# One stream of tile loads moved from SyncE's DMA queue to GpSimd's, in a fused state-space and attention layer

## The chip, the cores and the metric

The kernel runs on one core of one Trainium2 chip. The metric is the device time of one execution in microseconds (us). A difference under about 0.3% is what the spread of repeated runs of this kernel can hide.

## The reference, cut to what matters

A layer adds the results of two branches to its input `x` (4 batches, 1024 tokens, 128 features). The second branch is multi-head attention with a mixture of experts behind it. The first is a selective scan (Mamba), and the change lies in its loads:

```
xz = x @ W_in;  x_branch, z_branch = split(xz)
x_conv = silu(conv(x_branch))                      # 256 channels
dt, Bm, Cm = ... x_conv @ W_x ...                  # 16 states
h = exp(dt * A) * h + (dt * x_conv) * Bm           # step over 1024 tokens
y = sum_over_states(h * Cm)
out = ((y + x_conv * D_param) * silu(z_branch)) @ W_out
...
attn = softmax(q @ k.T / sqrt(8)) @ v              # 16 heads
```

In the kernel `u` is the product dt * x_conv, one row of 1024 tokens for each channel.

## The kernel before, in words

The program goes through stages one after the other, with a barrier between them: `project` (projections, convolution, `dt` and `u`, all stored to scratch in DRAM), `find_shifts` (row maxima for the softmax), `main_loop`, `merge`, `route` and `experts`. Only `main_loop` is changed.

`main_loop` does two things at once in 8 iterations of 16 tiles, 128 tiles in all. One is the attention of 8 heads: TensorE makes scores (L873), ScalarE takes their exponential (L858), TensorE multiplies by the values (L886). The other is the scan. A tile n holds 8 channels by 16 states on the 128 partitions, 1024 tokens long. For a tile

- SyncE loads `dt` (L757, `spread_dt`) and `u` (L751, `spread_u`): 8 rows of 4 KB, each repeated for 16 states, so 128 rows of 4 KB or 512 KB each. There are three buffers of each (`SPREAD` = 3).
- ScalarE makes the decay `exp(dt * rate)` in PSUM (L850), once every four exponentials of scores. There is one `decay` buffer, so decay n+1 waits for scan n.
- GpSimd multiplies `u` by the row of B into one of six `state` buffers (L836, `RING` = 6). This product needs `u` of the tile loaded, and the buffer's last user (tile n-6) summed by TensorE.
- VectorE scans (L921) with decay and product, then multiplies by C (L928). TensorE sums over states for two tiles together (L900).

All loads of this stage go through SyncE's one queue in program order, each held by a wait of its own: `dt` of tile n+3 waits until decay n is done (`decay_done`), `u` of tile n+3 until product n is done (`ub_done`). Between them, at fixed tiles, stand larger pieces: `stacks` (L563, L570, L745) loads the next heads' keys and queries twice per iteration, `values` the values, `gates` (L772) inputs of the last multiply, `heads_stored` (L738) stores. At the start of the stage the loads of tiles 0 to 2 stand ahead of those of `d_cols` (L789), for which VectorE waits before its first scan. GpSimd also copies values twice an iteration (`spread_v`, L822) and sets pads (L825, L826).

Of the kernel before, what the change touches and what calls it, by code (L numbers as in the profile page):

```python
# [19 lines left out]
BATCH, SEQ, D = 4, 1024, 128  # L20
# [5 lines left out]
STATE, TAPS, RANK = 16, 4, 64  # L26
CPT = P // STATE
# [532 lines left out]
def load_stacks(eng, scratch, i, g, q_stack, k_stack, loaded, pads_set=None):  # L560

    def load_k(r):
        eng.dma_start(k_stack[r * PARTS * DK:(r + 1) * PARTS * DK],  # L563
                      scratch.k[i, g].rearrange("j d h n -> d j (h n)")).then_inc(loaded, 16)

    for r in range(PARTS - 1):
        load_k(r)
    if pads_set is not None:
        eng.wait_ge(pads_set, 2)
    eng.dma_start(q_stack[0:QKROWS],  # L570
                  scratch.q[i, g].rearrange("r d h n -> (r d) (h n)").unsqueeze(1).to_broadcast([PARTS * DK, PARTS, GROUP * SEQ])
                  ).then_inc(loaded, 16)
    load_k(PARTS - 1)
# [105 lines left out]
def main_loop(nc, io, scratch, ident, a_rates, q_stack, k_stack, stack_loaded, y_gated):  # L679
# [3 lines left out]
    with ExitStack() as ctx:  # L683
        sb, ps, sem = allocators(nc, ctx, "main")
        RING, SPREAD, PROBS = 6, 3, 3
# [5 lines left out]
        u = [sb(f"u{i}", [P, SEQ]) for i in range(SPREAD)]  # L691
# [16 lines left out]
        u_loaded, dt_loaded = ([sem(f"{n}{i}") for i in range(SPREAD)] for n in ("u_loaded", "dt_loaded"))  # L708
        gate_loaded, sum_stored = ([sem(f"{n}{i}") for i in range(2)] for n in ("gate_loaded", "sum_stored"))
        score_ready, exp_done, prob_used, sum_copied = (sem(n) for n in ("score_ready", "exp_done", "prob_used", "sum_copied"))  # L710
        decay_done, ub_done, scan_done, hc_done, pair_summed = (
            sem(n) for n in ("decay_done", "ub_done", "scan_done", "hc_done", "pair_summed"))
# [10 lines left out]
        ALL_TILES, ALL_SUBS, ALL_EXPS = ITERS * TILES_I, ITERS * SUBS_I, ITERS * EXPS  # L723
        block = ctx.enter_context(nc.Block())

        def channels(n):

            k = n % TPSUB
            return n // TILES_I, n % TILES_I // TPSUB * SUB_CH + k % 2 * 32 + k // 2 * CPT

        @block.sync
        def _(sp):
            def heads_stored(p):

                i, g, c = p // PASSES, p % PASSES // N_HALF, p % N_HALF
                sp.wait_ge(sum_copied, p + 1)
                for h in range(GROUP):
                    sp.dma_start(scratch.heads[i * SLOTS + g, h, :, c * HALF:(c + 1) * HALF],  # L738
                                 head_sum[p % 2][h * VCOL:h * VCOL + DK + 1]).then_inc(sum_stored[p % 2], 16)

            def stacks(i, g):
                if i:
                    sp.wait_ge(prob_used, i * STEPS if g else i * STEPS - STEPS // SLOTS)
                    load_stacks(sp, scratch, i, g, q_stack[g], k_stack[g], stack_loaded[g])
                sp.dma_start(q_stack[g][QKROWS:QKROWS + SHIFT_PARTS], scratch.shift[:, i, g]).then_inc(stack_loaded[g], 16)  # L745

            def spread_u(n):
                i, ch = channels(n)
                if n >= SPREAD:
                    sp.wait_ge(ub_done, n - SPREAD + 1)  # L750
                sp.dma_start(u[n % SPREAD][:], scratch.u[i, ch:ch + CPT].unsqueeze(0).to_broadcast([STATE, CPT, SEQ])).then_inc(u_loaded[n % SPREAD], 16)  # L751

            def spread_dt(n):
                i, ch = channels(n)
                if n >= SPREAD:
                    sp.wait_ge(decay_done, n - SPREAD + 1)
                sp.dma_start(dt[n % SPREAD][:], scratch.dt[i, ch:ch + CPT].unsqueeze(0).to_broadcast([STATE, CPT, SEQ])).then_inc(dt_loaded[n % SPREAD], 16)  # L757

            def spread_bc(b):
                if b >= 2:  # L760
                    sp.wait_ge(hc_done, (b - 1) * HALVES * TILES_I)
                for rows, at in ((b_rows, 0), (c_rows, STATE)):
                    sp.dma_start(rows[b % 2][:], scratch.bc[HALVES * b, at:at + STATE].unsqueeze(1).to_broadcast([STATE, CPT, SEQ])
                                 ).then_inc(bc_loaded, 16)

            def gates(s):
                i, ch = s // SUBS_I, s % SUBS_I * SUB_CH
                if s >= 2:
                    sp.wait_ge(y_done, s - 1)
                for dst, src in ((xc, scratch.xconv), (zg, scratch.zgate)):  # L770
                    for c in range(N_HALF):
                        sp.dma_start(dst[s % 2][c * SUB_CH:(c + 1) * SUB_CH], src[i, ch:ch + SUB_CH, c * HALF:(c + 1) * HALF]).then_inc(gate_loaded[s % 2], 16)  # L772

            def values(i):
                if i:
                    sp.wait_ge(v_spread, SLOTS * i)
                sp.dma_start(v_rows[:], scratch.v[:, i]).then_inc(v_loaded, 16)

            stacks(0, 0)
            values(0)  # L780
            spread_dt(0)
            spread_bc(0)
            spread_u(0)
            for n in range(1, SPREAD):
                spread_dt(n)
                spread_u(n)
            stacks(0, 1)
            for c in range(N_HALF):
                sp.dma_start(d_cols[c * SUB_CH:(c + 1) * SUB_CH], io["L0_attn_D_param"].rearrange("(q p) -> p q", p=SUB_CH),  # L789
                             allow_slow_non_contiguous=True).then_inc(d_loaded, 16)  # L790
            gates(0)
            gates(1)
            for n in range(ALL_TILES):
                i, at = n // TILES_I, n % TILES_I
                if n + SPREAD < ALL_TILES:
                    spread_dt(n + SPREAD)
                    spread_u(n + SPREAD)
                if at == 1 and i:
                    stacks(i, 1)
                    heads_stored(i * PASSES - 1)  # L800
                if at == 2 and i % HALVES == 0 and i // HALVES + 1 < BATCH:
                    spread_bc(i // HALVES + 1)
                if at == 3 and i + 1 < ITERS:
                    values(i + 1)
                if at % (TILES_I // PASSES) == 1 and at > 1:
                    heads_stored(i * PASSES + at // (TILES_I // PASSES) - 1)
                if at == TILES_I // 2 + 2 and i + 1 < ITERS:
                    stacks(i + 1, 0)
                if at % TPSUB == 3 and n > TPSUB and n // TPSUB + 1 < ALL_SUBS:
                    gates(n // TPSUB + 1)  # L810
            heads_stored(ITERS * PASSES - 1)
            for i in range(2):
                sp.wait_ge(sum_stored[i], 16 * GROUP * ITERS * PASSES // 2)

        @block.gpsimd
        def _(pool):
            def spread_v(i, g):
                if g == 0:
                    pool.wait_ge(v_loaded, 16 * (i + 1))
                if i:  # L820
                    pool.wait_ge(prob_used, (i - 1) * STEPS + (g + 1) * STEPS // SLOTS)
                pool.tensor_copy(v_cols[g][:, :, :, 0:DK], v_rows[:, :, g * GROUP:(g + 1) * GROUP, :]).then_inc(v_spread, 1)  # L822

            for g in range(SLOTS):
                pool.memset(v_cols[g][:, :, :, DK + 1:VCOL], 0.0).then_inc(pads_set, 1)  # L825
                pool.memset(v_cols[g][:, :, :, DK:DK + 1], 1.0).then_inc(pads_set, 1)  # L826
            for n in range(ALL_TILES):
                i, at = n // TILES_I, n % TILES_I
                if n == 0:
                    spread_v(0, 0)  # L830
                pool.wait_ge(u_loaded[n % SPREAD], 16 * (n // SPREAD + 1))
                if n % (HALVES * TILES_I) == 0:
                    pool.wait_ge(bc_loaded, 32 * (i // HALVES + 1))
                if n >= RING:
                    pool.wait_ge(pair_summed, (n - RING) // 2 + 1)
                pool.tensor_tensor(state[n % RING][:], u[n % SPREAD][:], b_rows[i // HALVES % 2][:], ALU.mult).then_inc(ub_done, 1)  # L836
                if at == 2:
                    spread_v(i, 1)
                if at == TILES_I // 2 + 4 and i + 1 < ITERS:
                    spread_v(i + 1, 0)  # L840
# [668 lines left out]
```

## Time and profile before

| what | value |
|---|---|
| median of 3 runs | 1502.79 us (1500.82 to 1504.8) |
| the profiled execution | 1493.53 us |
| its span, first to last instruction | 1491.8 us |
| busy share of the span | PE 81%, VectorE 73%, ScalarE 71%, GpSimd 29% |
| SyncE's queue q1 | 236.62 MB, 61.7% of 16 DMA engines |
| GpSimd's queue q0 (indirect transfers of `experts`) | 4.20 MB, 1.0% |

The busy shares are means over all stages. Slices of the span are 37.3 us each; `main_loop` lies from slice 14 to slice 33. The queue called q1 is SyncE's, q10 ScalarE's and q0 GpSimd's.

### The profile page before, as it was taken

To read this page: it belongs to the slowest core of one execution; us is meant where nothing else is said; L and a number is where in the kernel's file an instruction comes from. 1 tells how busy PE (TensorE), PEld (TensorE's weight loads), DVE (VectorE), ACT (ScalarE), POOL (GpSimd) and SP (SyncE) were. 2 spreads that over 40 slices of the span, in tenths; PEclk is the share of its full clock that TensorE was granted. 3 is DMA by queue.
4 is the path that set the end of the run, shared out by engine and by line. 5 is a ranking of instruction groups with operands and counts; after the bars stand their busy time and mean duration, and the time that the engine had idled before them with its cause. 6 is when DMAs were issued, how large, how long until landed. Compare 5 with 4: busy or idle time off the path is not lost. (4 is left out here: it accounts for less than half of the span.)

```text
span 1491.8 us, 19927 instructions
## 1 busy us (share of the span) xinstructions
PE 1207.3 (81%) x6200; PEld 402.4 (27%) x6201; DVE 1094.6 (73%) x1993; ACT 1052.7 (71%) x1355; POOL 430.5 (29%) x243
## 2 busy tenths in 40 slices
PE   3688499999999298988788988889888886943992
PEld 1333122222222011111111111111111115933991
DVE  6888499999999277787577876778877772761442
ACT  3667399999999299898788987889888880011230
POOL 0012200000000234554344544344464430107044
PEclk9888555555555589999999999999999996856996
DMA  5369831111110699999999999999999949102233
GB/s 158 113 214 294 270 75 43 40 35 33 43 44 22 164 248 229 245 237 228 228 226 234 234 239 255 225 244 228 242 240 234 239 109 264 39 0 80 69 91 98
DMA packets 109020, 244.53 MB, mean 164 GB/s; under 512 B 19744, under 2 KB 52064, under 8 KB 105568
## 3 DMA queue, kind: packets, MB, share of 16 engines
q1 hardware_dynamic: 101456, 236.62, 61.7%
q0 software_dynamic: 2048, 4.20, 1.0%
q10 hardware_dynamic: 5424, 2.56, 0.7%
q8 instruction: 47, 0.77, 0.2%
q14 instruction: 45, 0.37, 0.1%
HBM read 199.82 MB, written 43.52 MB: 163 GB/s over the span
## 5 line engine op out<-in xcount | busy, mean ns | idle before, releaser
L858 ACT ACTIVATE main_prob<-main_score 128x1024 f32<-128x1024 f32 x512 | 490.1, 1030 | 39.1 <-PE main_score L873 39.0
L836 POOL TENSOR_TENSOR main_state<-main_u,main_b_rows 128x1024 f32<-128x1024 f32 x128 | 315.1, 2462 | 385.1 <-DMA main_u<-u 383.4
L921 DVE TENSOR_TENSOR_SCAN main_state<-main_decay,main_state 128x1024 f32<-128x1024 f32 x128 | 292.4, 2284 | 158.2 <-POOL main_state L836 113.1
L873 PE MATMUL main_score<-q_stack,k_stack 96*128 96x512 bf16 x1024 | 300.1, 397 | 116.1 <-ACT main_prob L858 105.5
L661 ACT ACTIVATE max_over<-max_gap 128x512 f32<-128x512 f32 x512 | 305.3, 597 | 27.7 <-PE max_second L649 20.4
L669 DVE CUSTOM_DVE_ANT_0 max_over<-max_second,max_over 128x512 f32<-128x512 f32 x512 | 313.0, 703 | 3.9 <-ACT max_over L661 3.9
L648 PE MATMUL max_gap<-max_k_max,max_q_max 32*128 32x512 bf16 x512 | 296.4, 580 | 22.0 <-DMA max_k_max<-k_gap_parts 20.5
L649 PE MATMUL max_second<-max_k_max,max_q_max 32*128 32x512 bf16 x512 | 308.1, 603 | 0.0
L886 PE MATMUL main_head_out<-main_prob,main_v_cols 128*32 128x512 f32 x2048 | 283.4, 626 | 0.6 <-ACT main_prob L858 0.6
L928 DVE TENSOR_TENSOR main_state<-main_state,main_c_rows 128x1024 f32<-128x1024 f32 x128 | 202.2, 1579 | 3.3
L850 ACT ACTIVATE main_decay<-main_dt,a_rates 128x1024 f32<-128x1024 f32 x128 | 143.9, 1124 | 75.4 <-DVE main_state L921 48.9
L873 PEld LDWEIGHTS main_score<-q_stack,k_stack 96*128 96x128 bf16 x1024 | 69.5, 98 | 470.9 <-ACT main_prob L858 370.6
L648 PEld LDWEIGHTS max_gap<-max_k_max,max_q_max 32*128 32x128 bf16 x512 | 50.7, 99 | 266.2 <-issue 243.2
L825 POOL MEMSET main_v_cols<- 128x736 f32 x2 | 1.4, 716 | 320.4 <-POOLq L583 320.4
L1385 ACT ACTIVATE moe_act_T<-moe_up 128x512 f32<-128x512 f32 x48 | 28.7, 597 | 90.3 <-PE moe_up L1347 90.3
L900 PE MATMUL main_scan_out<-main_state,main_pick 128*32 128x512 f32 x512 | 72.5, 639 | 0.0
L886 PEld LDWEIGHTS main_head_out<-main_prob,main_v_cols 128*32 128x32 f32 x2048 | 41.0, 109 | 115.7 <-issue 88.3
L307 POOL TENSOR_TENSOR proj_u<-proj_dt,proj_xc 128x1024 f32<-128x1024 f32 x7 | 17.8, 2548 | 139.8 <-DVE proj_dt L531 132.1
L316 PE MATMUL proj_ring<-proj_xnT,proj_w_in 128*128 128x512 f32 x64 | 38.2, 747 | 22.7 <-ACT proj_xnT L382 19.9
L1347 PE MATMUL moe_up<-moe_rowsT,moe_w_tile 128*128 128x128 f32 x384 | 52.6, 281 | 0.3 <-DVE moe_rowsT L1399 0.2
L1356 PE MATMUL moe_down<-w,moe_act_T 128*128 x384 | 52.0, 278 | 0.1
L1434 POOL DMA_INDIRECT moe_back<-expert_out,slot x32 | 30.4, 950 | 73.0 <-DMA expert_out<-moe_out 63.9
(153 smaller groups left out, 980.1 us busy)
## 6 DMA issues: line engine op xcount, KB each, us to landing
main_dt<-dt SPq DMA_DIRECT2D x128, 512.0 KB, 11.0
main_u<-u SPq DMA_DIRECT2D x128, 512.0 KB, 10.7
k_stack<-k_parts SPq DMA_DIRECT2D x48, 192.0 KB
q_stack<-q_parts SPq DMA_DIRECT2D x16, 576.0 KB
max_q_max<-q_parts SPq DMA_DIRECT2D x32, 256.0 KB
zgate<-proj_zg SPq DMA_DIRECT2D x8, 512.0 KB, 4.8
xconv<-proj_xc SPq DMA_DIRECT2D x8, 512.0 KB, 5.2
dt<-proj_dt SPq DMA_DIRECT2D x8, 512.0 KB, 4.4
```

The lines of the kernel that those rows point to most:

```text
L648: pe.matmul(gap[n % BUFFERS][:], q_max[g][PAIR:2 * PAIR, cols], k_max[g][PAIR:2 * PAIR, h, :], start=True, stop=True)
L649: pe.matmul(second[n % BUFFERS][:], q_max[g][0:PAIR, cols], k_max[g][0:PAIR, h, :], start=True, stop=True).then_inc(scored, 1)
L661: act.activation(over[n % BUFFERS][:], gap[n % BUFFERS][:], ACT.Relu).then_inc(gap_cut, 1)
L669: dve.tensor_tensor_reduce(out=over[n % BUFFERS][:], in0=second[n % BUFFERS][:], in1=over[n % BUFFERS][:], op0=ALU.add, op1=ALU.max, scale ...
L836: pool.tensor_tensor(state[n % RING][:], u[n % SPREAD][:], b_rows[i // HALVES % 2][:], ALU.mult).then_inc(ub_done, 1)
L850: act.activation(decay[:], dt[n % SPREAD][:], ACT.Exp, scale=a_rates[:, col:col + 1]).then_inc(decay_done, 1)
L858: act.activation(prob[step % PROBS][:, x % 2 * 2:x % 2 * 2 + 2, :], score[x % 2][:], ACT.Exp, scale=SCALE).then_inc(exp_done, 1)
L873: mm = pe.matmul(score[x % 2][:, k, :], k_stack[g][:, h * SEQ + m * P:h * SEQ + (m + 1) * P], q_stack[g][:, h * SEQ + c * HALF:h * SEQ + ( ...
L886: mm = pe.matmul(head_out[h * VCOL:(h + 1) * VCOL, :], v_cols[g][:, m, h, :], prob[step % PROBS][:, h, :], start=m == 0, stop=m == TPB - 1)
L900: mm = pe.matmul(scan_out[row:row + 32, :], pick[:, at:at + 32], state[(2 * y + k) % RING][:, c * HALF:(c + 1) * HALF], start=r == 0, stop ...
L921: dve.tensor_tensor_scan(h[:], decay[:], h[:], 0.0, ALU.mult, ALU.add).then_inc(scan_done, 1)
L928: dve.tensor_tensor(h[:], h[:], c_rows[n // (HALVES * TILES_I) % 2][:], ALU.mult).then_inc(hc_done, 1)
```

## The change

The function `spread_u` moves from SyncE's program into GpSimd's. The transfer, its source, its destination, its semaphore and its wait stay the same. The first three loads stand at the start of GpSimd's program, the load of tile n+3 right behind product n.

```diff
@@ SyncE
-            def spread_u(n):
-                i, ch = channels(n)
-                if n >= SPREAD:
-                    sp.wait_ge(ub_done, n - SPREAD + 1)
-                sp.dma_start(u[n % SPREAD][:], scratch.u[i, ch:ch + CPT].unsqueeze(0).to_broadcast([STATE, CPT, SEQ])).then_inc(u_loaded[n % SPREAD], 16)
...
             spread_dt(0)
             spread_bc(0)
-            spread_u(0)
             for n in range(1, SPREAD):
                 spread_dt(n)
-                spread_u(n)
...
                     spread_dt(n + SPREAD)
-                    spread_u(n + SPREAD)
@@ GpSimd
+            def spread_u(n):
+                i, ch = channels(n)
+                if n >= SPREAD:
+                    pool.wait_ge(ub_done, n - SPREAD + 1)
+                pool.dma_start(u[n % SPREAD][:], scratch.u[i, ch:ch + CPT].unsqueeze(0).to_broadcast([STATE, CPT, SEQ])).then_inc(u_loaded[n % SPREAD], 16)
+
+            for n in range(SPREAD):
+                spread_u(n)
+
...
                 pool.tensor_tensor(state[n % RING][:], u[n % SPREAD][:], b_rows[i // HALVES % 2][:], ALU.mult).then_inc(ub_done, 1)
+                if n + SPREAD < ALL_TILES:
+                    spread_u(n + SPREAD)
```

SyncE's queue before, in the middle of the first iteration, where the next keys and queries (`k_stack`, `q_stack`) are loaded; in brackets the semaphores that a row waits for:

```order
L757 DMA main_dt1<-dt 128x1x1024 [waits main_decay_done]
L751 DMA main_u1<-u 128x1x1024 [waits main_ub_done]
L563 DMA k_stack0<-k_parts 24x1x4096 [waits main_prob_used]
L563 DMA k_stack0<-k_parts 24x1x4096
L570 DMA q_stack0<-q_parts 72x1x4096
L563 DMA k_stack0<-k_parts 24x1x4096
L745 DMA q_stack0<-shift_parts 2x4096
L757 DMA main_dt2<-dt 128x1x1024 [waits main_decay_done]
L751 DMA main_u2<-u 128x1x1024 [waits main_ub_done]
```

The same place in the changed kernel, where `spread_dt` is L751:

```order
L751 DMA main_dt1<-dt 128x1x1024 [waits main_decay_done]
L563 DMA k_stack0<-k_parts 24x1x4096 [waits main_prob_used]
L563 DMA k_stack0<-k_parts 24x1x4096
L570 DMA q_stack0<-q_parts 72x1x4096
L563 DMA k_stack0<-k_parts 24x1x4096
L745 DMA q_stack0<-shift_parts 2x4096
L751 DMA main_dt2<-dt 128x1x1024 [waits main_decay_done]
```

The two loads of `u` are gone from around the stack loads; the order of the rest is unchanged. GpSimd before, at the ninth to eleventh product, each with its two waits:

```order
L836 TENSOR_TENSOR main_state0<-main_u0,main_b_rows0 128x1024 [waits main_pair_summed,main_u_loaded0]
L836 TENSOR_TENSOR main_state1<-main_u1,main_b_rows0 128x1024 [waits main_pair_summed,main_u_loaded1]
L836 TENSOR_TENSOR main_state2<-main_u2,main_b_rows0 128x1024 [waits main_pair_summed,main_u_loaded2]
L836 TENSOR_TENSOR main_state3<-main_u0,main_b_rows0 128x1024 [waits main_pair_summed,main_u_loaded0]
L836 TENSOR_TENSOR main_state4<-main_u1,main_b_rows0 128x1024 [waits main_pair_summed,main_u_loaded1]
```

GpSimd in the changed kernel, the first of these products and the two behind it:

```order
L836 TENSOR_TENSOR main_state0<-main_u0,main_b_rows0 128x1024 [waits main_pair_summed,main_u_loaded0]
L812 DMA main_u0<-u 128x1x1024 [waits main_ub_done]
L836 TENSOR_TENSOR main_state1<-main_u1,main_b_rows0 128x1024 [waits main_pair_summed,main_u_loaded1]
L812 DMA main_u1<-u 128x1x1024 [waits main_ub_done]
L836 TENSOR_TENSOR main_state2<-main_u2,main_b_rows0 128x1024 [waits main_pair_summed,main_u_loaded2]
L812 DMA main_u2<-u 128x1x1024 [waits main_ub_done]
```

A load now stands between any two products, and it waits for the product just ahead of it.

## Rows read from the trace of the kernel before

**Rows 1.** The page: span, and DMA busy tenths in 40 slices.
```profile
span 1491.8 us, 19927 instructions
...
DMA  5369831111110699999999999999999949102233
```

**Rows 2.** Timeline of ScalarE, decays: start, duration, line, shapes, idle before.
```profile
521.78 1.12 ACT L850 ACTIVATE main_decay<-main_dt,a_rates 128x1024 f32<-128x1024 f32 x1 [14.96 <-DVE main_state L921]
...
538.32 1.11 ACT L850 ACTIVATE main_decay<-main_dt,a_rates 128x1024 f32<-128x1024 f32 x1
...
548.22 1.11 ACT L850 ACTIVATE main_decay<-main_dt,a_rates 128x1024 f32<-128x1024 f32 x1
...
1219.41 1.15 ACT L850 ACTIVATE main_decay<-main_dt,a_rates 128x1024 f32<-128x1024 f32 x1
```

**Rows 3.** Waits from 540 to 1210 us: total us, times, longest.
```profile
POOL main_state L836 <- DMA main_u<-u: 357.4, 117, 12.2
...
DVE main_state L921 <- POOL main_state L836: 113.1, 30, 6.8
...
ACT main_prob L858 <- PE main_score L873: 35.6, 71, 1.8
ACT main_decay L850 <- DVE main_state L921: 33.9, 26, 2.8
...
ACT main_decay L850 <- DMA main_dt<-dt: 20.4, 9, 4.1
```

**Rows 4.** Waits of SyncE's queue, 540 to 1210 us.
```profile
SPq L751 <- POOL main_state L836: 81.9, 41, 3.5
```

**Rows 5.** Timeline of one stall, 896 to 916 us.
```profile
901.99 2.36 POOL L836 TENSOR_TENSOR main_state<-main_u,main_b_rows 128x1024 f32<-128x1024 f32 x1 [10.52 <-DMA main_u<-u]
...
904.45 2.29 DVE L921 TENSOR_TENSOR_SCAN main_state<-main_decay,main_state 128x1024 f32<-128x1024 f32 x1 [3.62 <-POOL main_state L836]
...
908.46 1.12 ACT L850 ACTIVATE main_decay<-main_dt,a_rates 128x1024 f32<-128x1024 f32 x1 [3.98 <-DMA main_dt<-dt]
```

**Rows 6.** DMA view, 530 to 1205 us: KB each, median us to landing.
```profile
DMA packets 46145, 159.35 MB, mean 236 GB/s; under 512 B 6606, under 2 KB 6606, under 8 KB 44058
...
q1 hardware_dynamic: 46102, 158.79, 96.0%
...
main_dt<-dt SPq DMA_DIRECT2D x121, 512.0 KB, 11.1
main_u<-u SPq DMA_DIRECT2D x121, 512.0 KB, 10.7
k_stack<-k_parts SPq DMA_DIRECT2D x42, 192.0 KB
q_stack<-q_parts SPq DMA_DIRECT2D x14, 576.0 KB
```

**Rows 7.** Windows: length, busy us of five engines, PE clock, DMA share, GB/s.
```profile
505.00:520.00 15.00, 3.69 (x12) 0.46 (x12) 0.60 (x1) 1.82 (x2) 5.76 (x3) 0.61 1.05 243
915.00:935.00 20.00, 17.55 (x107) 3.51 (x109) 16.39 (x10) 18.16 (x19) 13.24 (x6) 0.99 0.83 231
...
1256.00:1268.00 12.00, 12.00 (x98) 11.52 (x98) 7.26 (x24) 1.49 (x2) 2.53 (x2) 0.96 1.16 314
```

**Rows 8.** Groups of instructions, 540 to 1210 us: busy, mean ns, idle before.
```profile
L836 POOL TENSOR_TENSOR main_state<-main_u,main_b_rows 128x1024 f32<-128x1024 f32 x121 | 298.5, 2467 | 359.1 <-DMA main_u<-u 357.4 <-PE main_scan_out L900 1.5
...
L921 DVE TENSOR_TENSOR_SCAN main_state<-main_decay,main_state 128x1024 f32<-128x1024 f32 x121 | 276.4, 2284 | 131.5 <-POOL main_state L836 113.1 <-ACT main_decay L850 18.1
...
L928 DVE TENSOR_TENSOR main_state<-main_state,main_c_rows 128x1024 f32<-128x1024 f32 x120 | 189.1, 1576 | 3.1
```

**Rows 9.** Timeline of GpSimd in the last stage: two of 32 issues.
```profile
1342.87 0.96 POOL L1428 DMA_INDIRECT expert_in<-hidden,slot  x1 [0.30 <-issue]
1344.14 0.96 POOL L1428 DMA_INDIRECT expert_in<-hidden,slot  x1 [0.31 <-issue]
```

**Rows 10.** Timeline of VectorE at the start of the stage.
```profile
519.40 2.29 DVE L921 TENSOR_TENSOR_SCAN main_state<-main_decay,main_state 128x1024 f32<-128x1024 f32 x1 [21.92 <-DMA main_d_cols<-in_L_attn_D_param_dram]
```

## The prediction, as it was put on record

> **What bounds the kernel now.** I read the page first. Its slices of DMA activity show a plateau of nines over half the span [rows 1]: that is the changed stage, and nothing outside it is touched. So the question is what one tile of this stage costs and which wait ends last in it.
>
> ScalarE gives the beat. Where it waits for nothing but TensorE's scores, two decays lie 548.22 - 538.32 = 9.90 us apart with one more between them: 4.95 us per tile. From the decay at 521.78 to the last at 1219.41 there are 126 tiles in 697.6 us, 5.54 each [rows 2]. At 4.95 they would take 623.7, so 73.9 us are lost. The waits say where: ScalarE's decay waited 33.9 us for VectorE's scan and 20.4 us for `dt`; the 35.6 us for scores are 71 pauses of half a microsecond, most of which the beat of 4.95 us already holds [rows 3]. The scan in its turn waited 113.1 us for GpSimd's product, and the product 357.4 us for `u` [rows 3]. So late `u` is worth 33.9 us to ScalarE, not 357: the rest is slack of engines that are early. The reader should see that a large wait (357) shrinks at each step of the chain that leads to the bounding engine.
>
> Behind both waits stands one resource. Over 675 us the DMA engines are 96% busy and move 236 GB/s, nearly all of it from SyncE's queue [rows 6]. With a full backlog at the stage's start they reach a share of 1.05 and 243 GB/s [rows 7]. A load of 512 KB takes 11 us to land [rows 6], where 512 KB at 243 GB/s would be 2.2: it stands behind four others. Only between bursts is there air: a share of 0.83 in 20 us after a stall [rows 7].
>
> **What a burst does.** Twice in an iteration three loads of `k_stack` and one of `q_stack`, 3 x 192 + 576 KB = 1.18 MB, go into the queue [rows 6]: 4.9 us of transfers at 243 GB/s, ahead of the next `dt` and `u`. There are 14 such bursts in the stretch (14 loads of `q_stack`), so the 73.9 us are some 5 us per burst. One such stall shows both faces: product 10.5 us late for `u`, scan 3.6 us late for the product, then the next decay 4.0 us late for `dt` itself [rows 5].
>
> **The change part by part.**
>
> *Issues leave SyncE.* 128 issues go. SyncE has time: it waits for decays. What also goes is its wait for products, 81.9 us [rows 4], during which stores and stack loads behind it were held. No engine is recorded as waiting for those, so I count nothing; were they on the path, the gain would be part of the 73.9 us anyway.
>
> *Issues come to GpSimd.* The trace of before has no plain DMA on this engine. The nearest row is an indirect one: 0.96 us, and 1.27 us from one issue to the next [rows 9]. With the product at 2.47 us [rows 8] a tile costs GpSimd 3.74 us, of a beat of 4.95. 121 x 1.27 = 154 us lie in the 359 us in which it now idles [rows 8]. If the issue cost nothing, nothing changes; above 4.95 - 2.47 = 2.48 us GpSimd becomes the bound. I take 1.27 and a cost of zero on the path.
>
> *The new wait.* Each load waits for the product ahead of it on the same engine, so it holds up the next product by its issue alone. If GpSimd is early, that hides behind the six `state` buffers; if it catches up, its pace is 3.74 us per tile.
>
> *`u` runs ahead.* Before, `u` of tile n+3 was issued behind `dt` of n+3, so never earlier than decay n. Now it hangs on product n alone, and products may run ahead of scans as far as the six buffers let them, so `u` fills the air between bursts, and a burst in SyncE's queue no longer stands in front of it. The 33.9 us go, if the second queue gets its turn at the DMA engines.
>
> *`dt` pays.* `dt` has three buffers and hangs on the decay: from the end of decay n to the start of decay n+3 it has 3 x 4.95 - 1.1 = 13.7 us, and needs 11.1 [rows 6]: 2.6 us to spare. Loads of `u` now come in between. Each is 2.2 us of DMA time: one more ahead of `dt` is hidden, a second is not.
>
> *The start.* VectorE's first scan waits for `d_cols` until 519.40 [rows 10]; the first three `u` no longer stand ahead of it in the queue but share the engines with it, so about the same bytes pass first. GpSimd's pads come some 4 us later, under this wait of 21.9 us. Zero, at most 2 us either way.
>
> **The sum.** From below, bytes: the 159.35 MB of 675 us [rows 6] need 656 us at 243 GB/s, so with the engines never idle 19 us go, unless the rate itself changes. From above, nothing of the 33.9 us. I take half of the 33.9, 17 us, since `dt` gets late where `u` was; that is just inside the bound by bytes. The sum is made on the profiled execution, 1493.5, and gives 1476.5; the median of the runs stands 9.3 us above it, so **1486 us**, 1.1% faster.
>
> **The rivals.**
>
> *No change.* The transfers are the bound, and who asks for them makes no difference: what ScalarE does not wait for `u` it waits for `dt`. For it: 243 GB/s under full backlog against 236 in the mean [rows 6, 7], hardly 3% to win. Against it: a share of 0.83 between bursts [rows 7]. It gives 1503. The Trainium skill, DMA: Bandwidth & Descriptors, section Issuing engines are not separate DMA queues, says this as a rule: transfers from any engine run on the same 16 DMA engines and interleave, and a second issuing engine saves only issue time.
>
> *Slower: `dt` becomes the late operand.* Around a burst the second queue takes its turn while `dt` waits behind 1.18 MB in the first. If two loads of `u` pass it each time, that is 2 x 2.2 = 4.3 us per burst, 60 us for 14, less the 33.9 that `u` gives back: +26, 1529 us. It decides once `dt` needs over 13.7 us to land where it needs 11.1 now [rows 6]. Against it: once the six buffers are full, `u` asks for one load per tile only.
>
> *Slower: issuing costs GpSimd far more than the indirect row.* If VectorE's scan of 2.28 us [rows 8] held up each issue, a tile would cost GpSimd 3.74 + 2.28 = 6.0 us, above 5.54 by 0.5: 126 x 0.5 = 61 us more, 1564; held up by the multiply's 1.58 [rows 8] it would be 5.3, and no loss. Against it: the indirect issues are steady at 0.96 us, though VectorE is quieter there. The Trainium skill, SBUF — State Buffer, section SBUF: two separate sides, describes such a lock for some modes of VectorE: descriptors of GpSimd's transfers are then not written until the VectorE instruction ends. No row here shows it.
>
> *Much faster.* With two queues at work, SyncE's and ScalarE's, a later stage reaches a share of 1.16 and 314 GB/s [rows 7], from other sources. If the second queue lifts the rate to 265 GB/s, the bytes need 601 us of the 675 and ScalarE's beat binds; with a third of the 73.9 us left to bursts, 50 go: 1453.
>
> **How the numbers follow.** Forecast (5 to 31 us faster) 0.37; much faster 0.15; no change 0.20; `dt` late 0.20; dear issues 0.08. A difference under 0.3%, 4.5 us, can't be told from none. So faster 0.52, same 0.20, slower 0.28. The range runs from the much faster case, rounded to 1450, to the case of late `dt`, rounded to 1530; it leaves out dear issues and the far halves of these two. The likeliest case alone: 1472 to 1498.
>
> **What would show it.** If I am right: GpSimd's wait for `u` falls from 357 to under 150 us and turns partly into waits for TensorE's sums (L900); ScalarE's wait for the scan falls from 33.9 to under 10, and its wait for `dt` rises from 20.4 to between 30 and 45; `u` lands in under 9 us, `dt` in 11 to 13.5; the share rises from 0.96 to about 0.99 at 240 to 245 GB/s; GpSimd's issues show about 1 us each. Wrong: issues over 2.4 us, a `dt` that lands in over 14 us, or a rate clearly off 243 GB/s to either side, above all if transfers of the second queue move at a pace of their own.

## The result: 2.2% slower, and the profile after

The changed kernel took 1534.79 us in the median of five runs (1527.07 to 1546.14), the kernel before 1500.82 beside it (1499.08 to 1504.8). The ratio is 1.022, 95% interval 1.0186 to 1.0253. (Ratios here and below are those on record and can differ from the quotient of two medians; where that matters, both are given.) The forecast was 1486 us, and 1534.79 lies above the range too. The two profiled executions lie 52.6 us apart where the medians lie 34.0 apart, since that of before (1493.53 us) is shorter than its median and that after (1546.14 us) is the slowest of the five, so terms of the loss that are read from the two traces are too large. Line numbers move by two: the load of `dt` is now L751, the decay L852, the scan L923, the load of `u` L812.

The page of the changed kernel, span and DMA slices, answers to [rows 1]:

```profile
span 1544.4 us, 19927 instructions
...
DMA  5468711111111998998889988999898949102233
```

The plateau of nines has eights in it: the DMA engines, which were 96% busy in the stage before, are now less busy. The waits of the changed kernel from 540 to 1250 us (total us, times, longest), beside [rows 3]:

```profile
POOL main_state L836 <- PE main_scan_out L902: 235.4, 51, 12.6
DVE main_state L923 <- ACT main_decay L852: 174.7, 59, 8.6
...
ACT main_decay L852 <- DMA main_dt<-dt: 93.4, 25, 7.5
...
POOL main_state L836 <- DMA main_u<-u: 52.5, 24, 5.4
ACT main_prob L860 <- PE main_score L875: 39.7, 73, 1.8
POOL main_u L812 <- POOL main_state L836: 35.0, 118, 0.3
...
ACT main_decay L852 <- DVE main_state L923: 5.7, 7, 0.8
```

`u` is early, as meant: GpSimd's wait for it fell from 357.4 to 52.5 us, and GpSimd now waits for TensorE's sums, because all six `state` buffers are full. ScalarE's wait for the scan fell from 33.9 to 5.7, a gain of 28.2. But its wait for `dt` rose from 20.4 to 93.4, a loss of 73.0. The net is +44.8 us on the engine that sets the beat. The decays themselves, the second and the last as in [rows 2], agree:

```profile
520.39 1.12 ACT L852 ACTIVATE main_decay<-main_dt,a_rates 128x1024 f32<-128x1024 f32 x1 [12.22 <-DVE main_state L923]
...
1265.66 1.15 ACT L852 ACTIVATE main_decay<-main_dt,a_rates 128x1024 f32<-128x1024 f32 x1
```

That is 745.3 us where it was 697.6: +47.7 of the 52.6 us between the two executions. Nearly all of the slowdown is in this stage, and ScalarE takes it in this one wait. The DMA view from 530 to 1250 us (KB each, median us to landing), beside [rows 6]:

```profile
DMA packets 46229, 159.70 MB, mean 222 GB/s; under 512 B 6608, under 2 KB 6608, under 8 KB 44141
...
q1 hardware_dynamic: 28609, 95.13, 55.4%
q0 software_dynamic: 17576, 63.99, 36.8%
...
main_dt<-dt SPq DMA_DIRECT2D x121, 512.0 KB, 10.4
main_u<-u POOLq DMA_DIRECT2D x121, 512.0 KB, 10.5
```

The same bytes, at 222 GB/s for 236. The median landing of `dt` even got shorter, 10.4 us for 11.1: a median hides the 25 loads that were late. The longest landing in the whole trace tells more: of `dt` it rose from 21.8 to 25.6 us, of `u` it fell from 22.4 to 15.5. Last, GpSimd's lines from 540 to 1250 us (busy, mean ns, idle before and its releasers):

```profile
L836 POOL TENSOR_TENSOR main_state<-main_u,main_b_rows 128x1024 f32<-128x1024 f32 x121 | 300.3, 2482 | 288.4 <-PE main_scan_out L902 235.4 <-DMA main_u<-u 52.5
L812 POOL DMA_DIRECT2D main_u<-u x119 | 66.4, 558 | 38.0 <-POOL main_state L836 35.0 <-issue 3.0
```

An issue costs GpSimd 0.56 us and 0.30 us of waiting for its own product, beside a VectorE that is busy for 465 of the 660 us from 540 to 1200. The product's mean hardly moved, 2482 ns for 2467 [rows 8].

**What one stall looks like.** Four decays of ScalarE and the two products of GpSimd around them (start, duration, then idle before):

```profile
739.16 1.12 ACT L852 ACTIVATE main_decay<-main_dt,a_rates 128x1024 f32<-128x1024 f32 x1 [4.27 <-DMA main_dt<-dt]
747.12 1.12 ACT L852 ACTIVATE main_decay<-main_dt,a_rates 128x1024 f32<-128x1024 f32 x1 [3.15 <-DMA main_dt<-dt]
753.79 1.11 ACT L852 ACTIVATE main_decay<-main_dt,a_rates 128x1024 f32<-128x1024 f32 x1
758.45 1.15 ACT L852 ACTIVATE main_decay<-main_dt,a_rates 128x1024 f32<-128x1024 f32 x1
...
736.27 2.36 POOL L836 TENSOR_TENSOR main_state<-main_u,main_b_rows 128x1024 f32<-128x1024 f32 x1
...
752.05 2.37 POOL L836 TENSOR_TENSOR main_state<-main_u,main_b_rows 128x1024 f32<-128x1024 f32 x1 [12.56 <-PE main_scan_out L902]
```

The same stretch in windows of 4 us (the last two numbers are DMA share and GB/s):

```profile
740.00:744.00 4.00, 2.41 (x12) 0.43 (x12) 3.52 (x2) 3.97 (x5) 0.00 (x0) 0.84 1.04 229
744.00:748.00 4.00, 3.37 (x16) 0.59 (x12) 0.00 (x0) 0.88 (x1) 0.00 (x0) 0.73 0.76 227
748.00:752.00 4.00, 2.77 (x11) 0.45 (x12) 3.52 (x2) 3.06 (x4) 0.00 (x0) 0.69 0.75 219
752.00:756.00 4.00, 3.87 (x23) 0.71 (x22) 1.06 (x1) 3.13 (x4) 3.65 (x3) 0.88 0.02 8
```

ScalarE waits 4.27 and 3.15 us for `dt`; when the backlog has drained, the engines run dry, down to a share of 0.02. Nobody asks: the six `state` buffers wait to be summed, so GpSimd stands still for 12.56 us and asks for no `u`, and SyncE may ask for a `dt` only after a decay, which is late. Cut into 165 windows of 4 us, 540 to 1200 has 30 with a share under 0.8; the kernel before has 7. I read the difference so: in the kernel before both operands got late together, so their six buffers stood empty together, and the engines had work. That is argued, not shown.

Its place is typical. All 25 decays that waited for `dt` start 19 to 40 us after the issue of one of the 14 `q_stack` loads, and each of these is followed by one to three; the nine of the kernel before start 16 to 35 us after one. But more than the burst of 1.18 MB stood ahead of this stall: from 712 to 720 us SyncE had also issued the next rows of `b`, `c` and `v` and the inputs of `gates`.

### The profile page after: what moved, and what is told of

Its sections match the earlier page's. It is cut to its first block and busy times, and to the rows that moved or that the text cites. A ratio compares the mean times of both kernels' runs of the same rounds, so it can differ in the third digit from the quotient of the medians.

```text
span 1544.4 us, 19927 instructions
## 1 busy us (share of the span) xinstructions
PE 1222.9 (79%) x6200; PEld 407.6 (26%) x6201; DVE 1092.9 (71%) x1993; ACT 1051.8 (68%) x1355; POOL 498.1 (32%) x371
## 5 line engine op out<-in xcount | busy, mean ns | idle before, releaser
L923 DVE TENSOR_TENSOR_SCAN main_state<-main_decay,main_state 128x1024 f32<-128x1024 f32 x128 | 292.6, 2286 | 199.2 <-ACT main_decay L852 179.3
L875 PE MATMUL main_score<-q_stack,k_stack 96*128 96x512 bf16 x1024 | 308.0, 406 | 148.2 <-ACT main_prob L860 136.2
L836 POOL TENSOR_TENSOR main_state<-main_u,main_b_rows 128x1024 f32<-128x1024 f32 x128 | 319.1, 2493 | 301.9 <-PE main_scan_out L902 235.4
L852 ACT ACTIVATE main_decay<-main_dt,a_rates 128x1024 f32<-128x1024 f32 x128 | 144.1, 1126 | 117.6 <-DMA main_dt<-dt 99.7
L930 DVE TENSOR_TENSOR main_state<-main_state,main_c_rows 128x1024 f32<-128x1024 f32 x128 | 211.0, 1648 | 3.3
L812 POOL DMA_DIRECT2D main_u<-u x128 | 71.6, 559 | 361.7 <-POOLq L583 321.9
L902 PE MATMUL main_scan_out<-main_state,main_pick 128*32 128x512 f32 x512 | 76.7, 674 | 0.0
L1349 PE MATMUL moe_up<-moe_rowsT,moe_w_tile 128*128 128x128 f32 x384 | 52.5, 281 | 0.2 <-DVE moe_rowsT L1401 0.2
```

What stands on the lines that cost most here:

```text
L852: act.activation(decay[:], dt[n % SPREAD][:], ACT.Exp, scale=a_rates[:, col:col + 1]).then_inc(decay_done, 1)
L875: mm = pe.matmul(score[x % 2][:, k, :], k_stack[g][:, h * SEQ + m * P:h * SEQ + (m + 1) * P], q_stack[g][:, h * SEQ + c * HALF:h * SEQ + ( ...
L923: dve.tensor_tensor_scan(h[:], decay[:], h[:], 0.0, ALU.mult, ALU.add).then_inc(scan_done, 1)
L930: dve.tensor_tensor(h[:], h[:], c_rows[n // (HALVES * TILES_I) % 2][:], ALU.mult).then_inc(hc_done, 1)
L1349: mm = pe.matmul(up[j % BUF][:, c * P:(c + 1) * P], w1_tile[j % BUF][:, c * P:(c + 1) * P], rowsT[j % BUF][:], start=True, stop=True)
```

## The experiments

My theory after the result: around a burst the second queue is served by turns, so `u`, which can wait, is served at its full pace and `dt`, which can't, waits behind 1.18 MB that drain at what is left over. At one `u` per 4.95 us that leaves 243 - 106 = 137 GB/s, 8.6 us per burst where 4.9 would do: 3.7 us for each of 14, 52 us. Rivals: `u` asks too early (it runs ahead of the decays); a software queue, or a pair of queues, moves fewer bytes per second.

**Is it that `u` runs ahead?** The changed kernel, with each load of `u` held until the decay it waited behind before:

```
+                    pool.wait_ge(decay_done, n - SPREAD + 1)
```

> The changed kernel, with one wait more on each load of u: besides product n it waits for decay n, so that u no longer runs ahead of dt but is asked for at the pace of before, still on GpSimd's queue. If running ahead is the cause, the time comes back to that of before (ratio 0.995 to 1.005). If it is enough that u has a queue of its own and passes the stack loads while dt stands behind them, it stays slow (ratio 1.01 to 1.025). If the software queue lowers the DMA rate, it stays at 1.02 too, with a rate some 3% below before.

Measured 1526.44 us, 1.0183 (1.0139 to 1.0227). GpSimd's and ScalarE's waits from 540 to 1210 us:

```profile
POOL main_u L813 <- ACT main_decay L853: 297.9, 113, 7.1
...
ACT main_decay L853 <- DMA main_dt<-dt: 73.5, 28, 5.5
```

`u` is held back for 297.9 us and `dt` is late all the same. Running ahead is about a sixth of the loss (1.0220 to 1.0183), and as the intervals overlap it may be nothing; a queue of its own is enough. The rate was low here too, 225 GB/s for 236 from 540 to 1200 us, at a share of 0.95, as the third branch of the expectation had it, so this run alone does not tell lateness from a lower rate.

**Is it the bursts?** Both kernels with the stack loads of iteration 0 only; of the loads in `stacks` none is left in the others:

```
-                    load_stacks(sp, scratch, i, g, q_stack[g], k_stack[g], stack_loaded[g])
-                sp.dma_start(q_stack[g][QKROWS:QKROWS + SHIFT_PARTS], scratch.shift[:, i, g]).then_inc(stack_loaded[g], 16)
+                else:
+                    sp.dma_start(q_stack[g][QKROWS:QKROWS + SHIFT_PARTS], scratch.shift[:, i, g]).then_inc(stack_loaded[g], 16)
...
-                    pe.wait_ge(stack_loaded[g], (i + 1) * 16 * (STACK_LOADS + 1))
+                    pe.wait_ge(stack_loaded[g], 16 * (STACK_LOADS + 1))
```

> The kernel before without the 14 bursts of stack loads (iterations after the first go on with the keys and queries of the first). If the 73.9 us that the stage loses come from the bursts, it falls to near ScalarE's beat: 45 to 70 us less (ratio 0.953 to 0.97). If the DMA rate bounds it all along, only the 16.5 MB of the bursts go, 16.5 MB at 243 GB/s = 68 us less at most: the two agree here, so this run is the base for the next.

> The changed kernel without the same bursts. If dt is late because it stands behind the bursts while u passes them, the two kernels without bursts are equal, within 0.5% of each other (e2 minus 5 to plus 7 us), and the wait of decays for dt is under 20 us. If the second queue lowers the rate at all times, or costs GpSimd time, the gap of 2.2% stays: 25 to 35 us over e2.

1425.7 us (0.9516 of before) and 1428.51 (0.9533): without the bursts the change costs nothing that can be told apart. `dt` lands in 5.6 and 6.4 us (medians), and no decay from 540 to 1150 us waits for it in either. Two cautions: taking the bytes away frees the engines in general, so a lower rate would be hidden here as well; and the kernel before gains 1499.03 - 1425.7 = 73 us, a little over the 45 to 70 expected and about all of the 73.9 that its decays lose.

**The pace of the queues by itself.** Ahead of the stage, stretches in which `dt` and `u` are loaded 48 times each with no compute: both on SyncE's queue, then `u` on GpSimd's; in a second kernel also SyncE with ScalarE's queue, and GpSimd's alone (their own totals say nothing; `probe` names the queue of `u`):

```
+        probe("sync", [*gate_loaded, sem("third")], 0)
+        probe("gpsimd", u_loaded, 1)
```

> The changed kernel with two added stretches ahead of the main stage: 48 loads of dt and 48 of u with nothing waiting for them, first all from SyncE, then dt from SyncE and u from GpSimd, three buffers each. Each stretch moves 50.3 MB, 207 us at 243 GB/s. If the two queues only take turns, both stretches last the same within 1.5%, and dt and u advance side by side in both. If the software queue lowers the rate, the second lasts 2.5 to 6% longer; if it got more than its turn, u would end well ahead of dt in the second stretch.

> Three added stretches of 48 loads of dt and 48 of u with nothing waiting for them: all from SyncE; dt from SyncE and u from ScalarE; all from GpSimd. It asks what lowered the rate from 240 to 232 GB/s in the stretch with two queues. If it is GpSimd's queue, the stretch with ScalarE is at 240 and the one with GpSimd alone at 224 to 232 or lower. If it is two queues taking turns, whichever they are, the stretch with ScalarE is at 232 and GpSimd alone at 240.

The windows of the first kernel and then of the second, from one execution of each (DMA share and GB/s at the end):

```profile
505.00:700.00 195.00, 0.00 (x0) 0.00 (x0) 0.00 (x0) 0.00 (x0) 0.00 (x0) 0.50 1.04 240
725.00:905.00 180.00, 0.00 (x0) 0.00 (x0) 0.00 (x0) 0.00 (x0) 20.41 (x40) 0.50 1.03 232
```

```profile
505.00:700.00 195.00, 0.00 (x0) 0.00 (x0) 0.00 (x0) 0.00 (x0) 0.00 (x0) 0.50 1.03 239
715.00:885.00 170.00, 0.00 (x0) 0.00 (x0) 0.00 (x0) 0.00 (x0) 0.00 (x0) 0.50 1.03 268
912.00:1085.00 173.00, 0.00 (x0) 0.00 (x0) 0.00 (x0) 0.00 (x0) 40.73 (x80) 0.50 1.03 242
```

One queue moves 240 GB/s, SyncE's or GpSimd's (242). SyncE with GpSimd moves 3.3% less, 232; SyncE with ScalarE 12% more, 268. Neither explanation of the second run holds: GpSimd's queue alone is not slow, and two queues are not slow in general. In the mixed stretch of the first kernel the queues share evenly, 725 to 905 us:

```profile
q1 hardware_dynamic: 5727, 20.85, 51.9%
q0 software_dynamic: 5740, 20.89, 51.5%
```

So the two queues get even shares when both are full. The Trainium skill, DMA: Bandwidth & Descriptors, section Queues, rings and completion order, states that each engine goes round its queues packet by packet; the equal 20.85 and 20.89 MB agree.

**A hardware queue for `u` instead.** If the 232 GB/s of SyncE's queue with GpSimd's were the cause, ScalarE's queue should cure it (`u` issued behind one of ScalarE's exponentials):

```
+                if x % XPT == 3 and x // XPT + 1 + SPREAD < ALL_TILES:
+                    spread_u(x // XPT + 1 + SPREAD)
```

> The kernel before with the loads of u on ScalarE's queue, each two exponentials behind a decay, so that u has a queue of its own as in the changed kernel, but a hardware queue, and a pair that moved 268 GB/s in the stretch with nothing waiting. If a queue of its own for u is what hurts, because dt stands behind the bursts that u passes, this is slow too: ratio 1.005 to 1.02, with a wait of decays for dt over 70 us. If the rate of the pair of queues decides, the bytes need 162.5 MB / 268 GB/s = 606 us of 698, ScalarE's beat binds, and the ratio is 0.955 to 0.975 if ScalarE's issues of 0.52 us hide behind its exponentials; if none hides, 126 of them are 66 us and the ratio is near 1.0.

1534.84 us, 1.0205 (1.0132 to 1.0278): the same harm. ScalarE's waits and the landing, 540 to 1210 and 530 to 1205 us:

```profile
ACT main_decay L841 <- DMA main_dt<-dt: 84.2, 26, 6.2
...
ACT main_decay L841 <- DVE main_state L924: 3.5, 5, 1.0
```

```profile
main_u<-u ACTq DMA_DIRECT2D x115, 512.0 KB, 9.8
```

ScalarE pays nothing that shows for its issues: from 540 to 1200 us its busy time, 538.85 us, and its recorded waits, 119.1 us, fill all but 2 of the 660. GpSimd waited 367.3 us for `u`, as before the change, so `u` did not run ahead here. It is not GpSimd and not its kind of queue. It is that `u` left the queue of `dt`.

**Swap the operands:** `dt` on ScalarE's queue, `u` on SyncE's behind the bursts, all else as before.

```
-                    spread_dt(n + SPREAD)
...
+                if x % XPT == 3 and x // XPT + 1 + SPREAD < ALL_TILES:
+                    spread_dt(x // XPT + 1 + SPREAD)
```

> The two operands change places: `dt` alone on ScalarE's queue, `u` on SyncE's queue behind the bursts. Theory (whatever stays behind the bursts alone gets late, since the other queue is served by turns at its full pace): `u` is late now, the scan waits for GpSimd's product and ScalarE for the scan, 50 to 90 us in place of the 33.9 of before, while ScalarE's own wait for `dt` falls under 10 us; but a late `u` has the reserve of products and `state` buffers ahead of it, so the loss is smaller than the changed kernel's: ratio 1.000 to 1.020. Rival (`dt` is late in the changed kernel because a queue other than SyncE's is served first in general, bursts or not): `dt` is early and all gains, 0.98 to 0.99.

1515.77 us, 1.0068 (1.0034 to 1.0102; 1.0098 by the medians). The lateness changes sides (540 to 1210 us):

```profile
ACT main_decay L841 <- DVE main_state L924: 64.3, 30, 6.3
...
ACT main_decay L841 <- DMA main_dt<-dt: 6.5, 8, 1.9
```

The longest landing is now 25.6 us for `u` and 15.6 for `dt`, the mirror image of the changed kernel. Whichever operand stays alone behind the bursts is late. A late `u` costs a third to a half of what a late `dt` costs: GpSimd's wait of 371.7 us for it leaves 122.7 of VectorE for GpSimd and 64.3 of ScalarE for VectorE, as products and `state` buffers lie between. The stage in one window of the run with `u` on ScalarE's queue, then of this one (DMA share and GB/s at the end):

```profile
540.00:1200.00 660.00, 550.74 (x3157) 106.55 (x3156) 470.95 (x282) 538.85 (x562) 301.73 (x127) 0.93 0.94 225
```

```profile
540.00:1200.00 660.00, 555.96 (x3191) 108.09 (x3190) 473.16 (x285) 548.57 (x571) 296.26 (x127) 0.95 0.96 227
```

The pair of queues is the same and the rate per busy time no better in the second (225 / 0.94 = 239, 227 / 0.96 = 236), yet the times are 1534.84 and 1515.77 us. So this rate can't be all of the harm; which operand is late makes the difference.

**Keep the operands together.** Both on GpSimd's queue, in the order of before; and the other way, both on SyncE's with the stack loads on ScalarE's (in the diff one line of the first kernel, in GpSimd's loop, then two of the second, in ScalarE's, which issues the four loads of a burst over two tiles).

```
+                    spread_dt(n + SPREAD)
...
+                    if of % 2 == 0 and 0 <= of < 8 and 0 < turn < ITERS:
+                        stack_part(turn, g, of // 2)
```

> The changed kernel with the loads of dt on GpSimd's queue too, each ahead of the load of u of its tile and with its own wait for the decay. dt and u are in one queue in the order of before, and only the stack loads and the small pieces stay in SyncE's queue. If the cause is that dt stands behind the bursts and u does not, dt is now as early as u and decays wait for dt under 40 us in the stretch of 540 to 1250 us: ratio to before 0.98 to 1.005. If the cause is the rate of GpSimd's queue, the time stays at 1.01 to 1.03. If holding dt's loads behind products and decays on GpSimd costs more, ScalarE waits for products again and the time is over 1.02 too, but then with waits of the scan for GpSimd.

> The kernel before with the stack loads on ScalarE's queue, one after every second exponential, dt and u left together on SyncE's. Both operands now pass the bursts, and the two hardware queues together move more while a burst lasts. If turn-taking between dt and u was the harm of the change and the bursts are the stalls of before, the ratio is 0.96 to 0.985. If the 60 to 70 issues on ScalarE cost their 0.7 us each in full, 45 us, it is 0.99 to 1.01.

1510.17 us, 1.0057 (1.0021 to 1.0093), and 1497.12, 0.997 (0.9938 to 1.0001). The waits of the first (540 to 1210 us):

```profile
ACT main_decay L851 <- DVE main_state L922: 56.1, 34, 3.2
...
ACT main_decay L851 <- DMA main_dt<-dt: 4.5, 3, 1.9
```

`dt` is in time, as expected, and the time a hair over the 1.005 that was expected. What is left shows as a wait for the scan; GpSimd now has to issue `dt` and waits 112.1 us for decays to do so, which is a likely reason but was not tested. The second is a miss: 0.96 to 0.985 was expected, and the waits are those of before, 21.0 us for `dt` and 36.8 for the scan. Its 0.997 lies where dear issues on ScalarE were to put it, but ScalarE's busy time (564.43 us) and its recorded waits (95.5) fill the 660 us from 540 to 1200, so its issues cost nothing that shows. That the bursts pass on another queue does not help a stage whose DMA engines are 95% busy either way. But a second queue for the bursts does no harm when `dt` and `u` wait side by side.

**Is it that the burst is a lump?** One stack load per tile instead of four at once, in both kernels:

```
+                if 1 <= at <= 4 and i:
+                    stack_part(i, 1, at - 1)
```

> The changed kernel with the four stack loads of a burst issued one per tile, over four tiles, instead of together. If dt is late because 1.18 MB stand ahead of it at once, it now finds 0.2 to 0.6 MB: its wait falls from 93 us to under 40 and the ratio to before is 0.985 to 1.003. If the rate of SyncE's and GpSimd's queues together is the cause, the bytes and the rate are the same and the ratio stays at 1.015 to 1.025.

> The control to the run above: the kernel before with the stack loads issued one per tile. Four buffers instead of three gave it nothing, so bytes seem to bind it and not the bursts: ratio 0.99 to 1.003. If its stalls came from the bursts being bunched, 0.97 to 0.985.

1540.92 us, 1.0276 (1.0218 to 1.0335), and 1505.42, 1.0034 (0.9999 to 1.0069). My theory missed here: ScalarE still waits 69.8 us for `dt` from 540 to 1210 us, where under 40 was expected. The two times say less than they seem to, for the edit has a price of its own: the last load of a stack now comes late, and TensorE waits for it, 21.0 us in the first kernel and 11.7 in the second, where it had no such wait with the loads together. What is left is that to break up the lump takes away only a part of the wait for `dt`. That the bytes ahead of `dt` over several tiles count, against three buffers of it, fits this but is not shown by it.

**More patience.** Four `dt` buffers, then five, in the changed kernel; four of each operand in the kernel before:

```
-        RING, SPREAD, PROBS = 6, 3, 3
+        RING, SPREAD, DEEP, PROBS = 6, 3, 5, 3
```

> The changed kernel with four buffers of dt instead of three: dt has 18.7 us from request to use instead of 13.7. If dt late behind the bursts is the cause, most of its wait goes (93 us to under 40) and the ratio to before is 0.98 to 1.0. If the lower rate is the cause, the bytes bind: 162.5 MB at 232 GB/s are 700 us, as long as the stage before, and the ratio stays at 1.0 to 1.015.

> The changed kernel with five `dt` buffers instead of three (9.9 us more of patience, more than the 5.2 us that each burst now costs ScalarE). Theory (lateness is the whole loss, and the rate is the same): ScalarE's wait for `dt` falls below 30 us and the time comes to the kernel before, 0.997 to 1.004. Rival (a lower rate of the pair of queues): the wait for `dt` stays at 50 us or more, since deeper buffers bring no bytes, 222 to 232 GB/s, 1.005 to 1.010, where four buffers were.

> The kernel before with four buffers each of dt and u. It is the control to the run above: what 5 us more of patience are worth with one queue. If the bursts set the stalls and the engines have air between them, the ratio is 0.975 to 0.99; if bytes bind it all along, 162.5 MB at 240 GB/s are 677 us of 698, and it can't be below 0.986.

1517.29 us, 1.0073 (1.0034 to 1.0112); 1514.52, 1.0067 (1.003 to 1.0104); 1501.97, 1.0011 (0.9975 to 1.0048). By the quotients of the medians they are 1.0101, 1.0089 and 0.9999. The fourth buffer takes more than half of the loss, two thirds by the ratios, and the fifth nothing that can be told apart. To the kernel before, one more buffer of each gave nothing. The stage in one window of the kernel before, of the changed kernel, and of that with five buffers (DMA share, GB/s at the end):

```profile
540.00:1200.00 660.00, 571.97 (x3323) 111.65 (x3320) 499.68 (x296) 569.75 (x595) 307.84 (x133) 0.96 0.96 236
```

```profile
540.00:1200.00 660.00, 545.57 (x3092) 105.04 (x3091) 465.21 (x277) 529.12 (x553) 345.57 (x238) 0.93 0.93 221
```

```profile
540.00:1200.00 660.00, 553.62 (x3231) 108.01 (x3228) 500.46 (x287) 550.71 (x577) 354.79 (x246) 0.95 0.97 231
```

With five buffers the engines are busy again, 0.97 for 0.93, and what remains is a lower rate, 231 for 236 GB/s at no smaller share. So the loss has two parts: engines that run dry, about 1.5%, and fewer bytes per busy time, about 0.7% (by the medians 1.4 and 0.9). ScalarE's wait for `dt` stays, 61.7 us with four buffers and 67.5 with five, where under 40 and under 30 were expected; I take it to be for want of bytes now. For the rate the rival was right in both runs: my theory that lateness is all failed by those 0.7%.

**Does it help to take the bursts from `dt`?** The changed kernel with the stack loads of iterations 1 to 7 on GpSimd's queue, ahead of `u` (the diff, in GpSimd's loop); and the kernel before with the stack loads on ScalarE's queue and four buffers of each operand:

```
+                if at == 3 and i:
+                    stacks(i, 1)
```

> The changed kernel with the stack loads of iterations 1 to 7 put on GpSimd's queue too, ahead of `u`: `dt` alone on SyncE's queue. Theory (what stands behind the bursts is late): `dt` lands early, ScalarE waits for it under 15 us; `u` carries the bursts with its three buffers and the six of `state` ahead of the scan, and part of them shows as scan late for product; 0.98 to 1.003. Rival (the pair of queues moves fewer bytes per second): the engines stay busy and the rate under 232 GB/s holds the time at 1.005 or above whoever waits.

> The kernel before with the stack loads on ScalarE's queue, and four buffers each for `dt` and `u`. Theory (the order of service costs what patience can't hold): with 4.95 us more of patience for both operands and bursts served by turns beside them, the waits for both shrink, 0.98 to 0.997. Rival (bytes at some 234 GB/s bind, whoever waits): 0.995 to 1.002, where the same edits alone were.

The first: 1526.41 us, 1.0101 (1.0041 to 1.016; by the medians 1.0168, so its size is uncertain), a miss. ScalarE waited 53.8 us for `dt`. The rival came out: from 540 to 1200 us the share was 0.97 and the rate 228 GB/s. The DMA view of 710 to 730 us, just ahead of the longest wait:

```profile
q0 software_dynamic: 667, 2.49, 60.5%
q1 hardware_dynamic: 519, 1.88, 41.4%
...
main_dt<-dt SPq DMA_DIRECT2D x4, 512.0 KB, 22.4
...
main_b_rows<-bc_rows SPq DMA_DIRECT2D x1, 512.0 KB, 15.2
main_c_rows<-bc_rows SPq DMA_DIRECT2D x1, 512.0 KB, 21.2
```

`dt` still had other bulk ahead of it in its queue, the rows of `b`, `c`, `v` and the gates, and the queue got the smaller share, 1.88 MB to 2.49. The expectation had overlooked those loads. The second: 1491.73 us, 0.9936 (0.9889 to 0.9982), faster than both kernels and in the range of the theory. Its waits and DMA line, 540 to 1210 and 530 to 1205 us:

```profile
ACT main_decay L850 <- DVE main_state L940: 34.0, 30, 3.3
ACT main_decay L850 <- DMA main_dt<-dt: 4.8, 2, 3.9
```

```profile
DMA packets 46588, 160.79 MB, mean 238 GB/s; under 512 B 6689, under 2 KB 6689, under 8 KB 44496
```

Neither edit alone did as much (0.997, 1.0011), though the intervals overlap. `dt` is in time there, and the rate is 238 GB/s.

## Why the prediction was wrong

*Bound and resource.* Right: ScalarE sets the beat, and what it loses it loses to late operands behind busy DMA engines.

*Issues leave SyncE; issues come to GpSimd.* Zero on the path was right, though the price was too high: 1.27 us was taken from the indirect loads, 0.56 + 0.30 was measured. The rival of dear issues falls with it.

*`u` runs ahead.* The gain was right in kind and nearly in size: 28.2 of the 33.9 us.

*`dt` pays: the step that failed.* "One more ahead of `dt` is hidden, a second is not", and then, in the sum, half of the 33.9 given back. This set the reserve of 2.6 us, worked out from a median landing, against loads of `u` as if the burst itself were already paid for. But `dt` was late at bursts in the kernel before too, 20.4 us in nine waits, and there the burst's delay was shared with `u`. With turns, everything in SyncE's queue drains at a lower pace, the burst too; that is my reading, and the 52 us worked out from it fall short of what was measured. `dt` gave back not 17 but 73.0 us. The bound by bytes, at most 19 us to win, did not help either: it was worked out for engines that are never idle and for a rate that stays at 243 GB/s, and from 540 to 1200 us the share went from 0.96 to 0.93 and the rate per busy time from 236 / 0.96 = 246 to 221 / 0.93 = 238.

*The rival of late `dt`.* It named the place and the mechanism, and 1529 us lies 6 under the median. That it came so near is in part luck: its price per burst was 4.3 us, 60 in all, where the traces show 73.0, 5.2 per burst, and the lower rate was not in it. I gave it 0.20 because "once the six buffers are full, `u` asks for one load per tile only". That was read as relief. But one load per tile is enough for the harm (the paced kernel: 1.0183), and full buffers seem to add to it, since nobody asks while `dt` is late: the changed kernel has 30 windows with a share under 0.8, the paced one 15.

*The point from which it decides.* "Once `dt` needs over 13.7 us to land" is right for single loads, but a median of 10.4 us could not show it. I also wrote that the forecast would be wrong if `dt` landed in over 14 us, as if by the median; the forecast failed with a shorter median and a longest landing of 25.6 us. Another of its signs did come, a rate clearly off 243 GB/s: 222.

*Much faster, by the rate.* The row of 314 GB/s was of SyncE's with ScalarE's queue. That pair does more, 268 with nothing waiting, but SyncE with GpSimd does less, 232.

*No change.* The bytes were the same and the rate did not rise, but who asks did make a difference, since the order in which the bytes arrive changed. The Trainium skill, DMA: Bandwidth & Descriptors, section Issuing engines are not separate DMA queues, says that transfers from any engine run on the same 16 DMA engines and interleave. The mixed stretch without compute agrees, with 20.85 and 20.89 MB side by side in 180 us. It also says that issuing from several engines saves only issue time. There the measurement decides: SyncE's with ScalarE's queue moved 268 GB/s where SyncE's alone moved 239, and the change cost 2.2%.

What stays open: `u` on ScalarE's queue moved only 225 GB/s in the stage, though that pair moves 268 with nothing else going on. In every run that has `dt` and `u` on two queues and keeps the bursts, the engines moved 235 to 241 GB/s per busy time (the rate over the share) from 540 to 1200 us, and in every one that keeps them on one queue 243 to 250, whichever the queues were. Why the split lowers the rate was not settled, nor whether it comes from the order in which the bytes are asked for. By the profiled executions the two parts of the loss come out about even, by the medians three to two and by the ratios two to one.

## What to carry to other kernels

In this stage, bound by transfers, a second queue for one operand brought no more bytes per second, GpSimd's or ScalarE's; it changed whose bytes came first, and the operand in it overtook what stood behind bulk loads in the other. If operands must be split, put the one with the least reserve where it overtakes (1.0068 here, for 1.0205 the other way round); better, keep operands that are consumed together in one queue and move the bulk out, with one more buffer of each (0.9936). Read lateness from the total of waits and the longest landing, not from a median, and ask of each early operand what its full buffers will leave undone.

## What the runs showed of the hardware

Broadcast loads of 512 KB moved at 240 GB/s from one queue, SyncE's or GpSimd's alike (242); at 268 from SyncE's and ScalarE's together, and at 232 from SyncE's and GpSimd's, with a share of 1.03 to 1.04 each time. A busy share near one is thus no measure of the rate. And a plain DMA issue on GpSimd took 0.56 us, and none of 128 more than 0.754, beside a VectorE that was busy for 465 of 660 us.
